# Key tiles written between the query reads, tiles copied ahead of squares, first value blocks scaled on VectorE

**Profile.** One profiled execution on the slowest core, in us unless ns is written; L12 is line 12 of the kernel. 1 busy time (PEld: TensorE's weight loads), 2 busy tenths in 40 slices (PEclk: granted clock), 3 DMA queues, 4 the chain that ended last, 5 costly groups with the idle time before them and its releaser, 6 DMA issues. The chain is left out here.

```text
span 359.4 us, 5864 instructions; the slowest of 8 cores (356.3 to 359.4 us)
## 1 busy us (share of the span) xinstructions
PE 326.6 (91%) x1956; PEld 163.1 (45%) x1956; DVE 267.3 (74%) x539; ACT 242.7 (68%) x367; POOL 67.9 (19%) x58
## 2 busy tenths in 40 slices
PE   0799659779999798979999999999999999999996
PEld 0655214324454353434444783345444335444485
DVE  2587999889679878897747995557756786656994
ACT  1688768798899787959865926576365366364781
POOL 0022051111114511111131001111137221121100
PEclk9999967989999999999999999999999999999999
DMA  7957895950102231110069341010022010112041
GB/s 173 299 202 171 149 313 169 266 121 29 60 1 60 84 94 58 31 30 31 7 171 177 120 123 58 31 30 32 30 68 79 29 57 32 32 31 91 2 119 58
DMA packets 14685, 33.42 MB, mean 93 GB/s; under 512 B 3008, under 2 KB 5440, under 8 KB 13248
## 3 DMA queue, kind: packets, MB, share of 16 engines
q1 hardware_dynamic: 14656, 33.05, 33.4%
HBM read 29.77 MB, written 3.28 MB: 92 GB/s over the span
## 5 line engine op out<-in xcount | busy, mean ns | idle before, releaser
L766 DVE TENSOR_TENSOR ring<-ring 128x1024 f32<-128x1024 f32 x47 | 59.9, 1274 | 42.4 <-ACT ring L1326 42.3
L1507 POOL TENSOR_TENSOR hl<-hf,hh 128x512 f16<-128x512 f32 x36 | 44.9, 1248 | 243.2 <-ACT hh L1348 243.2
L1536 PE MATMUL wk<-xh,slots 128*128 128x512 f16 x260 | 69.1, 389 | 2.2 <-DVE hf L785 1.2
L1326 ACT ACTIVATE ring<-sim_pair 128x1024 f32<-128x1024 f32 x64 | 65.1, 1017 | 7.3 <-issue 3.9
L1640 PE MATMUL av<-ring,v_sb 128*64 128x512 f32 x256 | 63.6, 617 | 5.3 <-DVE ring L766 4.7
L1348 ACT ACTIVATE hh<-hf 128x512 f16<-128x512 f32 x36 | 22.5, 626 | 53.0 <-DVE hf L785 53.0
L1536 PE MATMUL wk<-xl,slots 128*128 128x512 f16 x130 | 39.6, 387 | 0.0
L1665 PE MATMUL acc<-slots,hh 128*128 128x256 f16 x144 | 39.3, 273 | 0.0
L1664 PE MATMUL acc<-slots,hh 128*128 128x256 f16 x144 | 39.3, 273 | 0.0
L1666 PE MATMUL acc<-slots,hl 128*128 128x256 f16 x144 | 39.3, 273 | 0.0
L1536 PEld LDWEIGHTS wk<-xh,slots 128*128 128x128 f16 x260 | 22.8, 99 | 36.2 <-issue 13.0
(11 more groups left out here) (282 smaller groups left out, 568.1 us busy)
## 6 DMA issues: line engine op xcount, KB each, us to landing
comb<-comb_rows SPq DMA_DIRECT2D x32, 256.0 KB, 3.4
slots<-w_exp SPq DMA_DIRECT2D x6, 1152.0 KB, 14.0
comb<-head_rows SPq DMA_DIRECT2D x28, 128.0 KB, 3.3
raw_wa<-wa SPq DMA_DIRECT2D x2, 1024.0 KB, 9.9
qt<-qk_rows SPq DMA_DIRECT2D x8, 256.0 KB, 5.3
qk_rows<-qk_st SPq DMA_DIRECT2D x6, 256.0 KB, 3.2
x_sb<-x SPq DMA_DIRECT2D x2, 512.0 KB, 8.1
kt<-qk_rows SPq DMA_DIRECT2D x4, 256.0 KB, 7.4
```

The source lines that it names most:

```text
L766: tt(tiles, tiles, tiles, ALU.mult).then_inc(square_done, 2)
L1326: a(ring[:, 2 * s % NR_:2 * s % NR_ + 2, :], sim_pair[s % 2][:, :, :], ACT.Relu).then_inc(relu_done, 2)
L1507: tt(hl[:, n % NH_, :], hf[:, n % 2, :], hh[:, n % NH_, :], ALU.subtract).then_inc(h_lo, 1)
L1536: ins = mm(dst, w[k], xx[k], start=first and i == 0, stop=last and i == n - 1)
```

**Starting point.**

| | us |
|---|---|
| median of 3 runs | 360.56 |
| lowest and highest run | 358.94 and 362.02 |
| the profiled execution's own time | 361.19 |
| span of its slowest core (core 1), profiled | 359.4 |
| spans of the other cores | 356.3 to 358.5 |

**Computes.**

```python
xn = layernorm(x)                                  # x: (16, 512, 256)
q, k, v = l2norm(queries), l2norm(keys), l2norm(values)   # 16 heads, 16 / 16 / 64 wide
attn = square(relu(einsum('bhid,bhjd->bhij', q, k)))
aggr = einsum('bhij,bhjd->bhid', attn, v)
attention = (tanh_norm(aggr) * tanh(silu(gates))) @ Wout
scores = sigmoid(xn @ router_weight.T)             # then two best groups of four, four best experts
routed = sum over e of combine[t, e] * down_e(silu(gate_e(xn)) * up_e(xn))
x + attention + routed + shared
```

**Patch.** It makes five moves and leaves the computation as it is.

- SyncE writes both key tiles after the first of the two halves of `qt` is read and before the second; `load_qk` takes the halves as an argument for that.
- ScalarE copies query and key tiles 1 to 3 out of PSUM first (with the router scores after tile 2) and squares them after; before, each was copied and squared in turn.
- TensorE takes the column sums of the squares of tiles 1 to 3 one value projection later each.
- VectorE takes the first 4 steps of the routing before the first value sum and 3 more after the second; those after them move up by seven.
- The first batch's first four value blocks are scaled by VectorE (`unit_v` of VectorE, which the second batch used already): two ahead of the rest of the routing in round 0, two in round 1; before, GpSimd did all four after its first expert part.

```diff
--- before.py
+++ after.py
@@ -466,9 +466,9 @@
                 sp.wait_ge(qk_lo, upto(b, NQ, n + 1))
                 sp.dma_start(qk_rows[n // 2][n % 2].rearrange("c p t -> p c t"), stage(b, n)).then_inc(qk_kept[n], 16)
 
-            def load_qk(b, kind):
-
-                for half in range(2):
+            def load_qk(b, kind, halves=range(2)):
+
+                for half in halves:
                     sp.wait_ge(qk_kept[2 * kind + half], upto(b, 16, 16))
                     rows = [qk_rows[kind][half, c].rearrange("(d m) t -> d m t", m=NP_) for c in range(2)]
                     both = qk_rows[kind][half].rearrange("c (d m) t -> (c d) m t", m=NP_)
@@ -502,10 +502,13 @@
             sp.dma_start(query_rows[:, :], row_table[:, PAIR_W:]).then_inc(small_loaded, 16)
             for n in range(FIRST_LOADS):
                 load_experts(n)
-            for kind in range(2):
-                for half in range(2):
-                    keep_qk(0, 2 * kind + half)
-                load_qk(0, kind)
+            keep_qk(0, 0)
+            keep_qk(0, 1)
+            load_qk(0, 0, (0,))
+            keep_qk(0, 2)
+            keep_qk(0, 3)
+            load_qk(0, 0, (1,))
+            load_qk(0, 1)
             load_experts(FIRST_LOADS)
             load_x(1)
             for n in range(FIRST_LOADS + 1, EA // LOAD):
@@ -1040,16 +1043,18 @@
             rest(eps_of(VAL, eps_v, 1))
             some(maxima, 2)
             rest(maxima)
+            dve.wait_ge(small_loaded, SMALL)
+            some(routing, 4)
             value_sums(0, 0)
             row_maxima(2, 3, side)
             value_sums(0, 1)
+            some(routing, 3)
             rest(scales(GU[0], 2, 3, side))
             for n in range(NQ):
                 qk_lengths(0, n)
             key_scales(0)
             value_sums(0, 2)
             low_chunk(0)
-            dve.wait_ge(small_loaded, SMALL)
             braid(constants(0), some_of(routing, 6))
             value_sums(0, 3)
             braid(value_scales(0, 0), some_of(routing, VN_STEPS))
@@ -1086,7 +1091,12 @@
                     hidden(b, i)
                     and_light()
                     if b == 0 and i == 0:
+                        unit_v(0, 0)
+                        unit_v(0, 1)
                         rest(routing)
+                    if b == 0 and i == 1:
+                        unit_v(0, 2)
+                        unit_v(0, 3)
                     if b == 0 and i == QUERY_SCALES_AT:
                         and_light(query_scales(0))
                     if b == 0 and i == 1:
@@ -1208,8 +1218,11 @@
 
             def upper_qk(b, n, bank):
 
-
-                sq, back = squares(b, n)
+                copy_qk(b, n, bank)
+                square_qk(b, n, bank)
+
+            def copy_qk(b, n, bank):
+
                 act.wait_ge(qk_full, upto(b, NQ, n + 1))
                 if b:
                     act.wait_ge(qk_kept[n % 2], upto(b, 16, 16 * (n // 2)))
@@ -1218,6 +1231,10 @@
                 if b == 0:
                     a(ring[:, n, :], bank[:, :], ACT.Copy, scale=QK_SCALE)
                 a(stage(b, n)[:, 0, :], bank[:, :], ACT.Copy, scale=QK_SCALE).then_inc(qk_hi, 1)
+
+            def square_qk(b, n, bank):
+
+                sq, back = squares(b, n)
                 if n >= back:
                     act.wait_ge(qn_full, upto(b, NQ, n - back + 1))
                 else:
@@ -1400,9 +1417,11 @@
             for half in range(2):
                 high_wa(VAL, value_cols(half))
             for n in range(1, NQ):
-                upper_qk(0, n, first_banks[n])
+                copy_qk(0, n, first_banks[n])
                 if n == SCORES_AFTER:
                     router_scores(0)
+            for n in range(1, NQ):
+                square_qk(0, n, first_banks[n])
             a(warm[:, :], id32[:, 0:1], ACT.Silu)
             for m in range(2 * NB):
                 raw_values(0, m, first_banks[(NQ + m) % len(first_banks)])
@@ -1508,9 +1527,6 @@
                     if n in UNIT1_AT:
                         for m in range(2):
                             unit_v(b, NB + 2 * UNIT1_AT.index(n) + m)
-                    if b == 0 and n == 0:
-                        for m in range(NB):
-                            unit_v(0, m)
 
             pool.memset(late_squares[:, :, :], 0.0).then_inc(set_done, 1)
             pool.memset(mix[:, :, E:ROWS], 0.0).then_inc(set_done, 1)
@@ -1749,8 +1765,8 @@
                 if m == NB:
                     pe.wait_ge(wa_lo, SPLIT_BEFORE)
                 project_values(0, m, first_banks[n % len(first_banks)])
-                if m + 1 < NQ:
-                    qk_sums(0, m + 1)
+                if 1 <= m < NQ:
+                    qk_sums(0, m)
                 if m == EARLY_TOPS_AFTER[0]:
                     pe.wait_ge(score_done, 1)
                     turn_tops(GU[0], 2, 3, side)
```

**Estimate beforehand.** The prediction took the start to be bound by one chain, from the late key writes and reads to the first scores. Its terms, 2.2 + 1 = about 3.2 us off 360.56, gave 357.4 us, likely between 355.4 and 359.4.

**Effect.** About level: a run takes 0.42% less time than it did.

| | kernel before | changed kernel |
|---|---|---|
| median of 20 runs, us | 360.81 | 359.40 |
| ratio to the kernel before, 95% interval | | 0.9958 (0.9943 to 0.9973) |
| again, beside a later experiment: ratio, interval | | 0.9944 (0.9924 to 0.9965) |
| profiled execution, its own time, us | 361.19 | 361.10 |
| its slowest core's span, us | 359.4 | 359.3 |

What follows compares the result with a forecast made beforehand.

Steps and rivals of the forecast that it cites:

- What the start gains should reach the end: From slice 10 TensorE is busy at nine tenths nearly throughout, so time gained at the start should shorten the whole.
- 2.2 us from the earlier keys: ScalarE before its first relu: with keys landing sooner, its 2.18 us wait goes and its chain gains 2.2 us.
- The other 1 us: ScalarE in round 1: perhaps 1 us more, as TensorE no longer makes it wait for the next expert.
- the scores would start near 44.2 us: First score step on TensorE: key reads about 4 us sooner, so scores could start near 44.2 instead of 48.22.
- it would end about 4 us sooner: Routing on VectorE: without GpSimd's blocks beside it and with seven steps in gaps, it ends about 4 us sooner.
- Two blocks in round 1, 1.4 us on VectorE, taken up by the wait for `comb`: VectorE, round 1: two value blocks cost about 1.4 us, mostly taken up by the 1.54 us wait for `comb`.
- The other side: Keys share queues with query reads, land no sooner; VectorE passes on 2.8 us of blocks: about 362.5 us; no separate chance.

Runs made afterwards that it cites:

- the key side of the change alone: Changed kernel with VectorE's and GpSimd's parts put back, keeping the transfer order, copies ahead of squares and later sums of squares; ratio 0.9989 to the kernel before.
- VectorE's side of the change alone: Kernel before with the VectorE and GpSimd parts (routing steps moved up, four value blocks on VectorE); SyncE, ScalarE, TensorE as before; ratio 0.9991.

**Why the prediction was wrong.**

**The main cause.** The kernel became faster by 1.4 us (ratio 0.9958), not 3.2. What made it faster is the routing, whose last step comes 3.7 us sooner behind the first expert's hidden part (4.9 us instead of 8.6). What kept the rest of the forecast back, as far as the runs show it, is that the time is the slowest core's, and part of what the change saves ends on some cores in a wait for a transfer: for `comb`, the combine weights of the first routed experts, or for the gate and output weights that ScalarE squares in round 3. A core's body is counted here from VectorE's first `hf`, the first expert's hidden part, to the last write of the output. In the profiles the change took 2.8 us off the median body (309.4 to 306.6), but 1.9 off the slowest (312.2 to 310.3). With both waits taken out of both kernels it takes 3.0 off the slowest (309.2 to 306.2), and all eight cores of the changed kernel need the same 306.1 to 306.2 us.

In the time, taking both waits out brings the changed kernel from 0.9944 of the kernel before to 0.9886, 2.1 us (2.6 from the first measurement's 0.9958), and the kernel before to 0.9957, 1.5 us. So the waits cost both kernels, and the changed one 0.6 to 1.1 us more. That difference is about as large as its own uncertainty, as the two ratios are known to 0.0027 and 0.0016 either way, and the runs of the two kernels with their waits were on another chip. Without the waits the change is worth 2.6 us by the ratios (0.9929) and 2.0 by the medians. How much of the missing 1.8 us is the waits' is therefore known only roughly; 0.2 to 0.5 is the sum's own, as the bodies without the waits fell by 2.7 to 3.0 us and not 3.2.

**"What the start gains should reach the end"** is the step that failed. It was argued from the busy digits of one core, and holds for an undisturbed one. Between the gain, at 44 to 53 us, and the full stretch from 90 us on lie two waits for transfers, at 60 and at 70 us, which on some cores end as late as before: on core 5 the one for the gate weights ended at 70.32 us before and at 70.49 after. That core, the slowest of the profile, waited 1.96 us there, TensorE then stood 3.42 us, and its granted clock was 0.50, 1.2 GHz, from 80 to 84 us. The waits stood in the kernel before too, up to 3.0 us a core, and the sum had no term for them behind round 1.

**The size for an undisturbed core was nearly right, by luck.** 3.2 us had been forecast; the median body fell by 2.8 us, and the median span in the profiles by 3.45.

**For the terms were not.** The sum took 2.2 us from the earlier keys. It was read off the core that had waited longest: there the first relu came 4.0 us behind the first hidden part, on the eight cores 1.7 to 4.0, median 2.5. It now comes 1.7 us behind on all, so at the relu this term measures 0.8 us. At the next expert it measures nothing: the second hidden part came 10.9 us behind the first on all eight cores of the kernel before, whether their relu had been late or not. With the key side of the change alone it still did, and the kernel showed no difference (ratio 0.9989, 0.9968 to 1.0010). The other 1 us stood for ScalarE's wait for the next expert in round 1. That wait was 0 to 0.9 us over the cores; it went with the key side alone, which gained nothing by it. That the scores would start near 44.2 us fits core 5's 44.24 by chance: the forecast was read off core 1, where they started at 42.56 us instead of 48.22.

**The routing was the path.** That it would end about 4 us sooner was right: its last step started 8.6 us behind the first hidden part before and 4.9 after. The second hidden part followed it, from 10.9 to 7.2 or 7.3 us, and the copy of its result for the combine weights came 7.2 us behind the first hidden part instead of 9.6 (medians). With VectorE's side of the change alone the routing's 4.9 and, on seven of eight cores, the 7.2 to 7.3 us were the same (8.0 on one), and the copy came at 7.7 as the median. By the rows, the 3.7 us that the routing gained are about 2.9 from steps no longer stretched beside GpSimd and 2.0 from steps taken ahead of the hidden part, less 1.2 for the two value blocks now in front; no run moved one of these alone. In the kernel before, five steps took 0.97 to 1.0 us each, one beside GpSimd's part of the hidden tile and four beside its value blocks, and such a step takes 0.23 us alone. The Trainium skill, "SBUF — State Buffer", section "SBUF: two separate sides", says that VectorE and GpSimd share a pair of ports as an exclusive lock, held for a whole instruction, even for VectorE operations with two SBUF inputs when GpSimd reads SBUF. The trace agrees: the steps had the length of GpSimd's blocks, 1.0 us each, and in the changed kernel the one step that still runs beside a block of GpSimd is the only long one (1.31 us for it and a short one).

**Two blocks in round 1, 1.4 us on VectorE, taken up by the wait for `comb`:** they measure 1.28 us. The wait they were to fill did not shrink: 0 to 1.9 us over the cores, where it was 0 to 1.5.

**Neither half alone shows in the time.** VectorE's side alone gave 0.9991 (0.9971 to 1.0010): three cores had the whole gain (306.0 to 306.8 us from the first hidden part to the end), but seven waited for the gate or output weights, one of them 3.6 us in all, and four for `comb`. The key side alone left no wait over 0.21 us in either place. The traces suggest why they need each other. VectorE's side brings the arithmetic forward, and the key side the loads queued behind the keys: the first of these is issued at 40.3 us in the kernel before and at 37.7 in the changed one (medians of the cores). This was argued from the traces and not isolated. Nor do the times prove it, as the two halves' ratios multiply to 0.9980, and with their intervals that is not clear of the whole change's 0.9958.

**The other side,** that the keys would land no sooner and VectorE pass its value blocks on, did not come: the scores started earlier (median 44.4 us instead of 46.6), and the 2.6 us of value blocks on VectorE were less than it saved.

What stays open: why one core's transfers land up to 4 us later than another's in the same execution, and how the missing time divides between the waits and what is before the first hidden part.

**What to carry to other kernels.**

Before a gain on one engine is carried to the end, list the transfers that are waited for between the gain and the stretch that is full, on every core and not on the profiled page's alone: a wait of 0 us on one core and 2 on another is a wait that the metric sees. Take a term from the median of the cores, not from the slowest, whose wait is the sum of its own bad luck. Where the transfers behind two waits are issued by one queue, taking one wait away can show nothing: 0.9966 without the wait for `comb` and 0.9932 without those for the weights, beside 0.9944 with both, and 0.9886 without either. Compare a core with itself, and times from an event that both kernels have: the slowest core of one profile beside the slowest of the other gave 4.0 us for the scores where the median core had 2.2.

**What the runs showed of the hardware.**

- TensorE at half its clock near 50 us cost next to nothing. In the changed kernel core 2 had a granted clock of 1.00 from 44 to 60 us and core 0 0.50 from 46 to 48, and both needed 306.8 us from the first hidden part to the end; VectorE was busy 15.7 of those 16 us on both. Without the two waits, cores 2 and 4 had 0.50 from 46 to 50 us and cores 0, 1 and 6 1.00, and all needed 306.1 to 306.2 us. The core whose clock fell near 80 us had stood first, so what the fall itself cost is not separated from the stand.
- A VectorE step of 128x64 float32 with two inputs took 0.23 us alone and 0.97 to 1.0 us beside GpSimd's products of 128x512 float32, which take 1.0 us each.
- With the 1 MB load of the gate weights issued ahead of the combine rows (four of 8 KB) VectorE waited 0.5 to 4.45 us for their read-back; with it behind them, 0 to 1.9 us.
- Cores reach their first hidden part 43.7 to 46.1 us after their own first instruction. With both waits behind it gone, 1.7 us were left between the typical and the slowest span.
